# A transformer block on eight cores: the key, value and query weights queued ahead of the second group of x

### What does this kernel compute?

```python
x = x + _layernorm(_L0_attn_ref(_layernorm(x), Wq, bq, Wk, bk, Wv, bv, Wo, bo,
                                W1, b1, W2, b2, g1, beta1, g2, beta2))
x = x + _layernorm(_L0_ffn_ref(_layernorm(x), w_gate, w_up, w_down))
# _L0_attn_ref: linear attention, 16 heads of 8 (elu(.) + 1 as the feature map of Q and K),
# residual, layer norm, relu(x @ W1 + b1) @ W2 + b2, residual, layer norm
def linear_attention(x, Wq, bq, Wk, bk, Wv, bv, Wo, bo):
    Q = x @ Wq + bq; K = x @ Wk + bk; V = x @ Wv + bv      # then elu(.) + 1 on Q and K
    ...
# _L0_ffn_ref: silu(gate) * up, then down; the inputs and weights of each of the three
# products are quantised to FP4 and back in blocks of 16
```

### What was edited?

Two loads of the SP queue trade places: the one of `w_at` is issued third and the one of group 1 of `x` fourth. The loads themselves, their sizes and semaphores, and the order of work on every other engine stay as they are.

```diff
             load(x_in[0][:, 0, :], tile_of(x, 0), first_x_loaded[0])
             load(bias_f[:, 0:D], bias_rows[:, :], bias_loaded)
+            load(w_at[:, 0:3 * D], w_attn[:, 0:3 * D], w_attn_loaded)
             load(x_in[1], group_of(x, 1), x_loaded[1])
-            load(w_at[:, 0:3 * D], w_attn[:, 0:3 * D], w_attn_loaded)
             for g in range(2, GROUPS):
                 load(x_in[g], group_of(x, g), x_loaded[g])
```

### What does the profiler show before the change?

One profiled execution on the slowest core, in us unless ns is written; L12 is line 12 of the kernel. 1 busy time (PEld: TensorE's weight loads), 2 busy tenths in 40 slices (PEclk: granted clock), 3 DMA queues, 4 the chain that ended last, 5 costly groups with the idle time before them and its releaser, 6 DMA issues.

```text
span 74.1 us, 1492 instructions; the slowest of 8 cores (72.8 to 74.1 us)
## 1 busy us (share of the span) xinstructions
PE 66.4 (90%) x426; PEld 55.3 (75%) x426; DVE 55.2 (75%) x197; ACT 53.4 (72%) x177; POOL 45.5 (61%) x95
## 2 busy tenths in 40 slices
PE   3994799999999999999999999899899899898910
PEld 2762798999998898998998968587658585695900
DVE  3397596799366992034379799999999999999650
ACT  3552266556799989999989699739697954998720
POOL 6691969980563920597642514769169277979850
PEclk9999999999999999999999999999999999999998
DMA  0779970000000000000000000000000000001232
GB/s 0 120 70 283 279 270 7 4 9 0 0 0 0 0 4 0 9 0 0 0 0 0 0 0 0 0 0 0 0 0 9 0 4 0 0 4 35 65 112 71
DMA packets 2624, 2.51 MB, mean 34 GB/s; under 512 B 428, under 2 KB 2360, under 8 KB 2616
## 3 DMA queue, kind: packets, MB, share of 16 engines
q1 hardware_dynamic: 2472, 2.35, 12.5%
q10 hardware_dynamic: 144, 0.07, 0.3%
HBM read 1.89 MB, written 0.52 MB: 33 GB/s over the span
## 4 chain that ended last, share of the span: by engine, by line
PE 39%; DVE 27%; POOL 8%; DMA 7%; ACT 6%; issue 5%; SPq 2%; POOLq 1%; DVEq 0%
DMA w_at<-in_w_attn 7%; PE bank L793 7%; PE bank L905 6%; PE bank L918 5%; DVE silu L1387 4%; PE bank L779 4%; POOL rstd L389 4%; DVE bank L1391 3%; DVE silu L1405 3%; PE bank L868 3%; ACT junk L507 2%; PE bank L858 2%; DVE h_y L1410 2%; PE bank L850 2%; POOL hq L430 2%
## 5 line engine op out<-in xcount | busy, mean ns | idle before, releaser
L389 POOL TENSOR_TENSOR rstd<-var_eps,minus_half 128x2 f32<-128x2 f32 x16 | 11.8, 744 | 17.6 <-ACT junk L507 14.7
L425 POOL TENSOR_TENSOR h_y<-silu,h_inv 128x352 f32<-128x352 f32 x8 | 6.7, 832 | 4.0 <-DVE h_inv L1401 4.0
L905 PE MATMUL bank<-x1T,w_ff 128*128 128x256 f32 x32 | 9.0, 382 | 0.0
L1008 PE MATMUL bank<-ones 128*128 128x256 bf16 x44 | 7.5, 334 | 1.2 <-DVE ones L1428 1.2
L918 PE MATMUL bank<-hidT,w_centred 128*128 128x256 f32 x32 | 7.7, 379 | 0.0
L1008 PEld LDWEIGHTS bank<-ones 128*128 128x128 bf16 x44 | 5.2, 121 | 2.9 <-DVE ones L1428 1.2
L568 ACT ACTIVATE hidT<-bank,col 128x256 f32<-128x256 f32 x16 | 7.1, 490 | 0.0
L918 PEld LDWEIGHTS bank<-hidT,w_centred 128*128 128x128 f32 x32 | 5.8, 190 | 0.8
L983 PE MATMUL bank<-wdT,hT 128*128 128x129 f32 (+1 forms) x48 | 6.4, 278 | 0.0
L962 PE MATMUL bank<-wgT,vT 128*128 128x352 f32 x16 | 6.2, 470 | 0.1
L983 PEld LDWEIGHTS bank<-wdT,hT 128*128 128x128 f32 (+1 forms) x48 | 5.8, 190 | 0.4
(11 more groups left out here) (161 smaller groups left out, 193.1 us busy)
## 6 DMA issues: line engine op xcount, KB each, us to landing
w_rows<-in_w_fp SPq DMA_DIRECT2D x1, 560.0 KB, 6.1
w_ff<-in_w_ffn SPq DMA_DIRECT2D x1, 512.0 KB, 6.7
out_y<-y_out SPq DMA_DIRECT2D x8, 64.0 KB, 1.6
x_in<-in_x SPq DMA_DIRECT2D x3, 128.0 KB, 5.3
w_at<-in_w_attn SPq DMA_DIRECT2D x1, 192.0 KB, 5.5
x_in<-in_x ACTq DMA_DIRECT2D x1, 64.0 KB, 2.6
x_in<-in_x SPq DMA_DIRECT2D x1, 64.0 KB, 2.4
w_at<-in_w_attn SPq DMA_DIRECT2D x1, 64.0 KB, 5.9
```

What stands on the lines that cost most here:

```text
L389: pool.tensor_tensor(of_group(rstd[n], g), of_group(var_eps[n], g), minus_half[:, :], ALU.pow).then_inc(rstd_ready[n], 1)
L425: pool.tensor_tensor(blocks(h_y[k]), blocks(h[k]), spread(h_inv[k], HB), ALU.mult).then_inc(h_y_ready, 1)
L905: nc.tensor.matmul(hid_psum[g][c], w_ff[:, c * P:(c + 1) * P], x1T[g], start=True, stop=True).then_inc(hid_done[c], 1)
L1008: nc.tensor.matmul(bank[b][:, 0:GN], ones3[:, 0:P], ones3[:, :], start=True, stop=True)
```

### What were the times without the change?

| | before |
|---|---|
| time, median of 3 (lowest to highest) | 75.16 us (74.97 to 76.38) |
| time of the profiled execution | 75.79 us |
| its span, slowest core (core 1) | 74.1 us |
| spans of cores 0 to 3 | 73.6, 74.1, 73.3, 73.3 us |
| spans of cores 4 to 7 | 72.8, 72.8, 72.9, 72.9 us |
| PE busy, core 1 | 66.4 us (90%) |
| DVE busy, core 1 | 55.2 us (75%) |
| ACT, POOL busy, core 1 | 53.4 us (72%), 45.5 us (61%) |
| `w_at` load (192 KB), issue to landing | 5.5 us |
| loads of groups 1 to 3 of `x`, median | 5.3 us |

### What happened to the run time?

Run time stayed within half a per cent, up by 0.46%.

| | before | changed |
|---|---|---|
| time, median of 20 each | 75.27 us | 75.73 us |
| ratio to before, 95% interval | 1 | 1.0046 [1.0027, 1.0066] |
| profiled execution: time, span of its slowest core | 75.79 us, 74.1 us | 75.54 us, 73.8 us |
| spans of cores 0 to 3 | 73.6, 74.1, 73.3, 73.3 us | 73.3, 72.8, 73.7, 72.7 us |
| spans of cores 4 to 7 | 72.8, 72.8, 72.9, 72.9 us | 73.8, 73.8, 73.8, 72.9 us |

The changed kernel is 0.46% slower, 0.35 us (0.0046 x 75.27), with an interval from 0.20 to 0.50 us (0.0027 and 0.0066 x 75.27). The medians lie 0.46 us apart.

The account below looks back on a forecast made before the run. The prediction took PE's start on the keys, held up by loads on core 1, to pass through to the end. With x landing second, keys start 0.5 us later: 75.16 + 0.5, about 75.7 us, range 74.9 to 76.4.

Parts of the forecast that it names:

- The start of the keys passes through to the end: PE, almost without a gap to about 50 us: core 5 begins keys 1.11 us before core 1, span 1.3 us shorter.
- The keys waited for the weights before: Core 1 before the change: PE ready for keys of group 0, weights land at 7.69 us, first product at 7.94 us.
- The bias parts come 0.73 us after x and the keys right behind: DVE, group 1: x lands at 7.6 us, bias parts done at 8.33 us, keys start at about 8.4 us.
- The second load of the pair lands about when the weights did, x at 7.6 us, and the start moves from 7.94 to 8.4 us: Both loads carry the same bytes together: weights about 6.8 us, x about 7.6 us; keys start 0.5 us later.
- u of group 1 has room: Turn of u on PE: u starts 2.2 us after x lands, done at about 10.4 us, wanted at 10.46 us.
- The way to not slower, with x landing hardly later and the keys 0.5 us earlier: Overlapping loads: bias parts done at 7.35 us, weights land at 7.3 us, keys about 0.5 us earlier, time 74.7 us.
- Slower by over 2% if x lands 1 us later and holds up PE a second time: x lands 1 us or more later than thought, u of group 1 holds up PE again; slower by over 2%: 0.08.

### Why was the prediction right?

The prediction was a small slowdown, 75.7 us and a ratio of 1.007 (75.7 / 75.16); measured were 75.73 us and 1.0046 [1.0027, 1.0066]. That the two times agree to 0.03 us is in part luck: the prediction started from 75.16 us, where the median of 20 is 75.27 us, and added 0.5 us, where the ratio gives 0.35 us. The main cause of the slowdown is that group 1 of `x` now lands second of the two loads, while two things wait for it: the last step of the bias split, for which the keys of group 0 wait, and `u` of group 1. With that load moved to the queue of ACT and the weights left third on SP, the kernel took 75.14 us, a ratio of 0.9998 [0.9977, 1.0019], beside 1.0067 for the changed kernel in the same set of runs. How the cost divides between those two waits is read from timelines only: with the bias step moved ahead of the wait for `x`, the changed kernel stayed at 1.0056 [1.0026, 1.0086].

- **The start of the keys passes through to the end.** It does: over the 16 cores of the two profiles the span less that start is 65.97 to 66.36 us. That held as long as PE kept its clock and `u` of group 1 was there in time.
- **The keys waited for the weights before.** Right for the late cores. With the bias split finished early in the kernel before (6.33 us on core 1) PE still waited there until 8.56 us for the weights, and the time did not change measurably (ratio 1.0015 [0.9983, 1.0047]). But most cores of the profile did not wait long for them: six of eight started at 6.77 to 7.00 us. The weights could therefore give back little.
- **The bias parts come 0.73 us after x and the keys right behind.** Right to a few hundredths: on the late cores of the changed kernel, the first product came 0.83 us after the statistics started, with the bias parts as releaser, where the weights had been followed after 0.25 us. That is 0.58 us more behind the second of the pair.
- **The second load of the pair lands about when the weights did, x at 7.6 us, and the start moves from 7.94 to 8.4 us.** The direction is right, the level only roughly. In two profiles of the changed kernel `x` was in use on its latest core at 6.87 and at 7.49 us, and the keys started at 7.70 and 8.32 us at the latest. The start of 7.94 us before was itself that of an execution 0.5 us above the median (75.79 against 75.27 us). The step of 0.5 us stands at the upper end of the interval of 0.20 to 0.50 us, and a repeat beside other executions of the kernel before gave a ratio of 1.0067, which is 0.50 us (0.0067 x 75.18), so the runs do not show whether it was too large.
- **u of group 1 has room.** It had, 0.18 to 0.34 us on two late cores (done at 9.53 and 9.36 us, turned at 9.71 and 9.70 us), but that is nearly all that separates the two links. With the bias step ahead of the statistics the keys no longer waited for `x` on most late cores, and PE waited up to 0.74 us for `u` instead; the kernel stayed slower than before. So the prediction named the link that comes first and gave no price to the one behind it, which by the timelines costs nearly as much. Its 2.2 us from the landing to the start of `u` was also read from a core where something else held `u` up. DVE does the statistics of group 2 ahead of `u` of group 1, and on core 1 of the kernel before it waited 0.93 us for `x` of group 2:

```profile
8.04 0.49 DVE L1238 BATCH_NORM_STATS2 stats_<-x_in 128x6 f32<-128x128 f32 x2 [0.93 <-DMA x_in<-in_x]
...
8.44 0.59 DVE L1271 TENSOR_SCALAR u<-x_in,mean_var_,rstd 128x128 f32<-128x128 f32 x2
```

In the changed kernel DVE did not wait there, and `u` waited for POOL's `rstd` of its own group: it started 2.01 to 2.02 us after the statistics on the late cores and was done 2.66 to 2.67 us after them, where the prediction's times give 2.8 us (10.4 less 7.6 us). That the two are near is luck.

- **The way to not slower, with x landing hardly later and the keys 0.5 us earlier.** Some cores went that way (core 1 started at 6.72 us, with statistics at 5.83 us), but both profiles have late cores beside them, and the slowest core counts. Over the executions that the ratios use, the median span of the slowest core was 74.0 us in the first comparison and 73.9 us in the repeat, where that of the kernel before beside it was 73.4 us.
- **Slower by over 2% if x lands 1 us later and holds up PE a second time.** With the load of group 1 behind that of group 2 as well the time was 78.15 us, 3.7% slower, on executions with cores at the lower clock. The second cost was another one: the clock fell to 1.2 GHz for about 3.4 us on some cores around the end of an idle stretch of PE. Cores that kept their clock turned `u` 2.84 to 2.85 us after the statistics, with no wait for it.

The landings followed the order of issue where the traces show both. On core 5 of the changed kernel the weights, issued at 1.75 us, took 4.6 us and so landed at about 6.35 us, and `x` landed behind them at 6.67 us. With the load of group 1 one place further back (fifth), its statistics started at 6.99 to 7.86 us on the eight cores, where the two profiles of the changed kernel have 5.83 to 7.49 us. The Trainium skill, "DMA: Bandwidth & Descriptors", section "Queues, rings and completion order", says that on each DMA engine the descriptors of a queue are taken in ring order, but that a later one may finish its write before an earlier one. The order of the landings here agrees with the first half; no run here shows the second.

### What carries over to other kernels?

Before a load is moved up, look at what waits for the load that it displaces, in the program order of every engine and not only by data: here a bias step that has nothing to do with `x` stood behind a wait for `x`. Where a first wait is removed, work out how much earlier the next one would have let the engine go; here, by the timelines, it was 0.24 to 0.40 us. And a change of order within one queue only hands the wait on: here the load that went early on a second queue took the slowdown away (ratio 0.9998 against 1.0067), though it made nothing faster than before.

### What was not expected of the hardware?

- The same load lands at very different times on the eight cores of one execution. In one profile of the changed kernel the statistics of group 1 started between 5.88 and 7.49 us, and on cores that kept the full clock the spread went whole into the spans (72.8 us for 5.88 us, 74.4 us for 7.49 us). Since the slowest core counts, a mean over the cores understates such a wait.
- The lower clock came with idle stretches of PE of 1.13 to 1.87 us (1.32 and 1.44 us on cores 7 and 3 of the changed kernel; 1.13, 1.29 and 1.87 us with `x` behind group 2), either before their end or up to 0.4 us behind it. It did not come with stretches of 1.22, 1.24, 1.36 and 2.10 us on other cores of that last run, nor with 1.94 us in the kernel before with its bias step moved. So the length of the idle stretch alone does not decide. Where the clock fell, the step from the keys to the turn of `u` took 3.5 to 3.7 us instead of 2.0 us. The Trainium skill, "TensorE: Matmul & The Clock Gate", section "What's actually happening", says that "the default state is throttled, and activity releases the throttle"; the granted clock of 0.50 around the end of an idle stretch, and of 1.00 again after about 3.4 us, most of it busy with products, agrees.
- A second queue brought the load in early: issued by ACT at 1.2 us it landed 2.2 to 3.6 us later, where from fourth place on SP it had been issued at 2.15 us and landed 4.52 us later on core 5. The weights on SP still landed 3.8 to 5.0 us after their issue.
